# Two graph layers on one core: edge work in units of two 256-edge halves in place of 512-edge items

## The edit

The 512 edges of an item become two halves of 256 edges, each with its own block and its own chunk, so that one unit can serve two blocks. 464 halves make 232 units. The block numbers of a unit's two halves are packed in one table entry, the chunk numbers in another. What was loaded once per item at one offset is loaded once per half, except the codes and marks, which `prepare` now lays out by unit; sums that went to one block go to two. The tables of `prepare` come from indirect gathers of rows of `dst_pad` and `src_pad` in place of 50 counting passes and a product by a choice matrix.

```diff
+HT = 256
+HH = IT // HT
+NCH = -(-E // HT)
+NT = NCH + NB - 1
-NI = (E + NB * (IT - 1)) // IT
+NI = NT // HH
+        def both(eng, row, i, base, each, top):
+            v = eng.value_load(row[0:1, bass.ds(i, 1)], min_val=0, max_val=base * base - 1)
+            return [nc.s_assert_within(k * each, 0, top, skip_runtime_bounds_check_because="the tables hold no more")
+                    for k in (v % base, v // base)]
...
# prepare: GpSimd gathers, in place of sides() on ScalarE and choose() on TensorE
+                        for t, v, k in ((got_dst, dst_pad, 0), (got_next, dst_pad, 1), (got_src, src_pad, 0)):
+                            for g in range(GT):
+                                nc.gpsimd.indirect_dma_start(
+                                    out=t[:, g, 0:HT], out_offset=None, in_=v[0:EP].rearrange("(n e) -> n e", e=HT),
+                                    in_offset=bass.IndirectOffsetOnAxis(ap=chunk_i[:, k, g:g + 1], axis=0)).then_inc(s_got, 16)
+                        for g in range(STEPS):
+                            low(pool, g - 2)
-                        for k in range(6):
-                            sides(k)
...
# layer 0, SyncE
-            off = sp.value_load(items_row[0:1, bass.ds(i * 2, 1)], min_val=0, max_val=OFF_MAX)
-            row = sp.value_load(items_row[0:1, bass.ds(i * 2 + 1, 1)], min_val=0, max_val=NB * P)
+            rows = both(sp, blocks_row, i, BLOCKS, P, NB * P)
-            sp.dma_start(lo_t[:, s, 0:IT], mark_d[bass.ds(off, IT)].partition_broadcast(P)).then_inc(ld[s], 16)
-            sp.dma_start(fd_t[:, s, :], dst_d[0][bass.ds(row, P), :]).then_inc(ld[s], 16)
+            sp.dma_start(lo_t[:, s, 0:IT], mark_d[bass.ds(i * IT, IT)].partition_broadcast(P)).then_inc(ld[s], 16)
+            for h in range(HH):
+                sp.dma_start(fd_t[:, s, h, :], dst_d[0][bass.ds(rows[h], P), :]).then_inc(ld[s], 16)
...
# layer 0, TensorE (the same split at L1227 for layer 1)
-            for k in range(3):
-                last = nc.tensor.matmul(A[b][:, :], fd_t[:, s, k * C:(k + 1) * C], oht[:, g, :], ...)
+            for h in range(HH):
+                mine_of = slice(h * HT, (h + 1) * HT)
+                for k in range(3):
+                    last = nc.tensor.matmul(A[b][:, mine_of], fd_t[:, s, h, k * C:(k + 1) * C], oht[:, g, mine_of], ...)
+            if after(i, 1):
+                pe.wait_ge(acc_scaled, i)
-                last = nc.tensor.matmul(accp[b][:, 0:2 * C], oh_e[:, b, j, :], we_t[:, b, j, :],
-                                        start=(j == 0), stop=(j == TJ - 1), skip_group_check=True)
+                last = nc.tensor.matmul(accp[b][:, j // (TJ // HH), :], oh_e[:, b, j, :], we_t[:, b, j, :],
+                                        start=(j % (TJ // HH) == 0), stop=((j + 1) % (TJ // HH) == 0), skip_group_check=True)
...
# layer 0, VectorE: one add for each half
-            nc.vector.tensor_tensor(mine, mine, accp[s % 2][:, 0:2 * C].rearrange("p (k c) -> p k c", k=2),
-                                    ALU.add).then_inc(acc_done, 1)
+            if h == 0:
+                dve.wait_ge(acc_scaled, i + 1)
+            else:
+                dve.wait_ge(acc_begun, i + 1)
+            nc.vector.tensor_tensor(sums[h], sums[h], accp[s % 2][:, h, :].rearrange("p (k c) -> p k c", k=2),
+                                    ALU.add).then_inc((acc_begun, acc_done)[h], 1)
...
# layer 1, SyncE
-            off = sp.value_load(items_row[0:1, bass.ds(i * 2, 1)], min_val=0, max_val=OFF_MAX)
-            row = sp.value_load(items_row[0:1, bass.ds(i * 2 + 1, 1)], min_val=0, max_val=NB * P)
+            rows = both(sp, blocks_row, i, BLOCKS, P, NB * P)
+            offs = both(sp, chunks_row, i, CHUNKS, HT, EP - HT)
-            sp.dma_start(lo_t[:, s, :], code_d[bass.ds(off, IT)].partition_broadcast(P)).then_inc(ld[s], 16)
-            sp.dma_start(pd_t[:, s, :], dst_d[1][bass.ds(row, P), :]).then_inc(ld[s], 16)
-            for t in (OF_H, OF_A):
-                sp.dma_start(in_t[t, s, :], ea32[:, bass.ds(off, IT)]).then_inc(ld[s], 16)
-            sp.dma_start(in_t[OF_SH, s, :], ea16[:, bass.ds(off, IT)]).then_inc(ld[s], 16)
+            sp.dma_start(lo_t[:, s, :], code_d[bass.ds(i * IT, IT)].partition_broadcast(P)).then_inc(ld[s], 16)
+            for h in range(HH):
+                there = slice(h * HT, (h + 1) * HT)
+                sp.dma_start(pd_t[:, s, h, :], dst_d[1][bass.ds(rows[h], P), :]).then_inc(ld[s], 16)
+                for t in (OF_H, OF_A):
+                    sp.dma_start(in_t[t, s, there], ea32[:, bass.ds(offs[h], HT)]).then_inc(ld[s], 16)
+                sp.dma_start(in_t[OF_SH, s, there], ea16[:, bass.ds(offs[h], HT)]).then_inc(ld[s], 16)
...
# aggregation: all four scalings on ScalarE, two sums, two adds
-            OWN = [TJ - 1 + s % 2 for s in range(U)]
+            OWN = [TJ for s in range(U)]
-            at = dve.value_load(items_row[0:1, bass.ds(i * 2 + 1, 1)], min_val=0, max_val=NB * P)
+            rows = both(dve, blocks_row, i, BLOCKS, P, NB * P)
-            nc.vector.tensor_tensor(mine, mine, accp[s % R][:, :], ALU.add).then_inc(acc_done, 1)
+            for h in range(HH):
+                sums = acc1[:, bass.ds(rows[h], C)]
+                if h:
+                    dve.wait_ge(acc_begun, i + 1)
+                nc.vector.tensor_tensor(sums, sums, accp[s % R][:, h, :], ALU.add).then_inc((acc_begun, acc_done)[h], 1)
```

More of the change, by code:

```diff
@@ L42 @@
 NO_NODE = NP + P
+BELOW, ABOVE = -1, P
 CODE = (127 + 76) * P
+FAR_EDGE = 1 << 20
 U = 8
@@ L47 @@
 LAPS = NI // U
-assert (NO_NODE + CODE) // P < 255 and NI == 2 * P and LAPS % 2 == 0 and P < EP // IT <= 2 * P
-assert NI % U == 0 and NBT % 2 == 0 and (OFF_MAX + IT) <= EP
+PAIRS_OF_LAPS = -(-LAPS // 2)
+CHUNKS, BLOCKS = 512, 64
+assert NI * HH == NT and NI % U == 0 and NI % QUADS == 0 and NBT % 2 == 0
+assert (CODE + ABOVE) // P < 255 and NCH <= CHUNKS and NB <= BLOCKS and NO_NODE < FAR_EDGE
 def item(lap, u, d=0, turn=U):
@@ L375, in prepare @@
[L375 to L386, removed]
+                bias = free[:, 0:3 * C]
+                ends_i = sb("pr_ends_i", [P, GT, 2], I32, st)
+                ends = sb("pr_ends", [P, GT, 2], F32, st)
                 edge = sb("pr_edge", [P, NBT], F32, st)
-                side = sb("pr_side", [P, NBT], F32, st)
+                side = sb("pr_side", [P, GT, 2, NB], F32, st)
@@ L389, in prepare @@
                 ones = sb("pr_ones", [P, P], F32, st)
[L390 to L396, removed]
+                line = sb("pr_line", [P, 6, NB], F32, st)
@@ new lines, in prepare @@
+                ge = sb("pr_ge", [P, GT, NB], F32, st)
+                gx = sb("pr_gx", [P, GT, NB], F32, st)
+                half = sb("pr_half", [P, GT, 2], F32, st)
+                chunk_i = sb("pr_chunk_i", [P, 2, GT], I32, st)
+                base = sb("pr_base", [P, GT], F32, st)
+                back = sb("pr_back", [1, NT, 2], F32, st)
+                got_src = sb("pr_got_src", [P, GT, HT], I32, st)
+                got_dst = sb("pr_got_dst", [P, GT, HT + 1], I32, st)
+                got_next = sb("pr_got_next", [P, GT, HT], I32, st)
@@ L397, in prepare @@
+                near = sb("pr_near", [P, GT, HT], F32, st)
+                source = sb("pr_source", [P, GT, HT], F32, st)
+                flag = sb("pr_flag", [P, GT, HT], F32, st)
+                code_i = sb("pr_code_i", [P, GT, HT], I32, st)
+                code = sb("pr_code", [P, GT, HT], BF16, st)
+                mark = sb("pr_mark", [P, GT, HT], BF16, st)
+                mine_i = sb("pr_mine_i", [P, 1], I32, st)
                 stats = sb("pr_stats", [P, 3, NBT], F32, st)
-                s_in = sem("pr_in", st)
@@ L426, in _ @@
                     def _(sp):
-                        for k, v in enumerate((before, here)):
-                            sp.dma_start(v[:, :], dst_pad[k:k + EP].rearrange("(p q) -> p q", q=EQ)).then_inc(s_in, 16)
+                        sp.wait_ge(s_const, 1)
+                        borders = dst_pad[0:EP].rearrange("(n e) -> n e", e=HT)[:, 0:2]
+                        sp.dma_start(ends_i[:, 0:FULL, :], borders[0:FULL * P, :].rearrange("(g p) k -> p g k", p=P)).then_inc(s_ends, 16)
+                        sp.dma_start(ends_i[0:LEFT, FULL, :], borders[FULL * P:NCH, :]).then_inc(s_ends, 16)
                         for k in range(2):
@@ L440, in _ @@
[L440 to L453, removed]
+                        sp.wait_ge(s_half, 1)
@@ new lines, in _ @@
+                        sp.dma_start(halves_d[0:WHOLE * P, :].rearrange("(g p) k -> p g k", p=P), half[:, 0:WHOLE, :]).then_inc(s_half_out, 16)
+                        sp.dma_start(halves_d[WHOLE * P:NT, :], half[0:TAIL, WHOLE, :]).then_inc(s_half_out, 16)
+                        sp.wait_ge(s_half_out, 32)
+                        sp.dma_start(back[:, :, :], halves_d.rearrange("(a t) k -> a t k", a=1)).then_inc(s_back, 16)
+                        for g in range(STEPS):
+                            store_rows(sp, g)
```

(111 more changed lines are left out.)

229 lines of the change are left out of this document (81 added, 148 removed).

## The computation

```python
def layer0(feat, ...):                     # 4 heads of 32 channels
    f_src, f_dst, f_v = feat @ W_src.T + b_src, feat @ W_dst.T + b_dst, feat @ W_v.T + b_v
    a = f_src[src] + f_dst[dst]
    e = jnp.where(a >= 0, a, 0.2 * a)
    sa = edge_softmax(e, dst)              # per channel, over the edges of one destination
    return segment_sum(f_v[src] * sa, dst)
def layer1(x, edge_attr, edge_sh, ...):
    h = silu(silu(edge_attr @ fc1 + b1) @ fc2 + b2)
    msg = silu(x[src] @ W_node * (h @ fc3 + b3) + edge_sh @ W_sh)
    alpha_in = concatenate([x[src, :64], x[dst, :64], edge_attr])
    a = silu(silu(alpha_in @ aW1 + ab1) @ aW2 + ab2) @ aW3 + ab3
    alpha = softmax(a, axis=0).mean(axis=1)      # over all edges, 8 heads
    out = x + segment_sum(msg * alpha, dst) @ W_out
    return layernorm(out)
h = relu(layernorm(x));  x = x + layer0(h, ...)
h = relu(layernorm(x));  x = x + layer1(h, ...)
```

## The kernel as it stood

| what | value |
|---|---|
| median of 3 runs | 3560.11 us (3554.31 to 3572.47) |
| profiled execution, its own time | 3550.91 us |
| span of its profile | 3549.0 us |
| mean granted TensorE clock | 0.953 of full speed |
| PE busy | 2820.5 us (79%) |
| DVE busy | 2527.7 us (71%) |
| POOL busy | 2086.3 us (59%) |
| ACT busy | 2042.0 us (58%) |
| last VectorE operation of `prepare` | at 149.84 us |
| first load of `layer1_edges` by SyncE | at 1678.07 us |
| L505, 50 passes of ScalarE in `prepare` | 49.6 us busy |

### Profiler output for the unedited kernel

One profiled execution on the slowest core, in us unless ns is written; L12 is line 12 of the kernel. 1 busy time (PEld: TensorE's weight loads), 2 busy tenths in 40 slices (PEclk: granted clock), 3 DMA queues, 4 the chain that ended last, 5 costly groups with the idle time before them and its releaser, 6 DMA issues. The chain is left out here.

```text
span 3549.0 us, 77412 instructions
## 1 busy us (share of the span) xinstructions
PE 2820.5 (79%) x17156; PEld 1992.3 (56%) x17380; DVE 2527.7 (71%) x4445; ACT 2042.0 (58%) x4527; POOL 2086.3 (59%) x2160
## 2 busy tenths in 40 slices
PE   1577777777777777734999999999999999958885
PEld 0355555555555555522566666666666666647774
DVE  5699999999999999984445444544544454467776
ACT  6355555555555555544555555555555555568885
POOL 0277777777777777712667767767767677600001
PEclk9899999999999999977999999999999999989998
DMA  3545444444444444414777777777777777646662
GB/s 71 173 143 147 142 141 142 140 142 144 143 140 144 143 144 144 130 37 123 203 203 219 212 203 215 217 205 212 218 206 211 208 217 210 199 130 204 200 203 84
DMA packets 391736, 595.69 MB, mean 168 GB/s; under 512 B 73317, under 2 KB 237855, under 8 KB 391682
## 3 DMA queue, kind: packets, MB, share of 16 engines
q0 software_dynamic: 98304, 268.57, 26.6%
q1 hardware_dynamic: 242626, 247.55, 25.0%
q10 hardware_dynamic: 50752, 78.99, 6.5%
HBM read 501.15 MB, written 93.68 MB: 168 GB/s over the span
## 5 line engine op out<-in xcount | busy, mean ns | idle before, releaser
L1202 POOL DMA_INDIRECT l_G<-rows_d,l_sidx x1024 | 1005.4, 982 | 427.7 <-issue 282.1
L807 POOL DMA_INDIRECT l_G<-rows_d,l_sidx x1024 | 1011.3, 988 | 330.7 <-issue 305.0
L1330 ACT ACTIVATE l_h<-l_H,l_cols 128x512 f32<-128x512 f32 x512 | 350.8, 685 | 608.5 <-PE l_H L1237 588.8
L875 PE MATMUL l_accp<-l_we,l_ohe 128*128 128x256 f32 x2048 | 493.0, 384 | 0.0
L831 PE MATMUL l_A<-ident,l_G 128*128 128x128 f32 x1024 | 173.0, 293 | 370.9 <-DVE l_oht L978 323.6
L1394 DVE TENSOR_TENSOR big<-l_SC,l_b 128x512 f32<-128x512 f32 x256 | 177.1, 692 | 399.4 <-PE l_SC L1266 397.4
L875 PEld LDWEIGHTS l_accp<-l_we,l_ohe 128*128 128x128 f32 x2048 | 376.6, 194 | 42.0
L831 PEld LDWEIGHTS l_A<-ident,l_G 128*128 128x128 f32 x1024 | 112.3, 145 | 470.7 <-DVE l_oht L978 231.4
L1266 PEld LDWEIGHTS l_SC<-big,l_h 128*128 128x128 f32 x2048 | 265.2, 192 | 148.9 <-issue 148.9
L1556 PE MATMUL ag_accp<-ag_msg,ag_pick 128*128 128x128 f32 x2048 | 286.4, 287 | 73.7 <-ACT ag_msg L1540 32.8
L903 ACT ACTIVATE l_qe<-l_A 128x512 f32<-128x512 f32 x256 | 153.3, 599 | 318.9 <-PE l_A L834 210.9
(11 more groups left out here) (182 smaller groups left out, 5759.5 us busy)
## 6 DMA issues: line engine op xcount, KB each, us to landing
msg_d<-l_msg ACTq DMA_DIRECT2D x256, 256.0 KB, 2.2
ag_msg<-msg_d SPq DMA_DIRECT2D x256, 256.0 KB, 2.8
l_G<-rows_d,l_sidx POOLq DMA_INDIRECT x2048
l_lo<-mark_d SPq DMA_DIRECT2D x256, 128.0 KB, 2.9
l_lo<-code_d SPq DMA_DIRECT2D x256, 128.0 KB
l_in<-in_ea_dram SPq DMA_DIRECT2D x512, 64.0 KB
l_fd<-dst_d SPq DMA_DIRECT2D x256, 96.0 KB, 3.4
l_pd<-dst_d SPq DMA_DIRECT2D x256, 96.0 KB
```

What stands on the lines that cost most here:

```text
L807: nc.gpsimd.indirect_dma_start(out=G[:, s, j, :], out_offset=None, in_=rows_d[0][:, :], in_offset=bass.IndirectOffsetOnAxis(ap=sidx[:, hal ...
L875: last = nc.tensor.matmul(accp[b][:, 0:2 * C], oh_e[:, b, j, :], we_t[:, b, j, :], start=(j == 0), stop=(j == TJ - 1), skip_group_check=True)
L1202: nc.gpsimd.indirect_dma_start(out=G[:, s, j, :], out_offset=None, in_=rows_d[1][:, :], in_offset=bass.IndirectOffsetOnAxis(ap=sidx[:, hal ...
L1330: nc.scalar.activation(out_t[:, s % 2, :], in_p[:, :], ACT.Silu, bias=cols[:, col:col + 1]).then_inc(ready, 1)
```

## Forecast, written ahead of the run

VectorE was to limit layer 0 and SyncE to become layer 1's limit. Savings of 50 (layer 0), 57 (layer 1) and 17 (preparation) less 20 (aggregation) gave about 100 us less: 3465 us, range 3385 to 3580.

## Timing with the edit

The edit cost 4.0% of the run time.

The changed kernel takes 3701.83 us, the median of 8 runs (3695.02 to 3708.02), against 3558.99 us for the kernel before (8 runs): 1.0399 times as long, 95% interval 1.0382 to 1.0416. It is slower by 143 us, where 3465 us had been predicted. The profiled execution spans 3704.3 us, 155.3 us more than before.

What follows compares the result with a forecast made beforehand.

Steps and rivals of the forecast that it cites:

- 5.9 us is my estimate: Layer 1: SyncE's cycle per unit, 5.5 us with added loads plus unpacking, becomes the limit; saves about 57 us.
- The strongest way to the other side: Layer 1: unpacking and holding make SyncE's cycle 6.6 us; 105 us more there, kernel about 3610 us.
- 14% given to a slower kernel: Whole kernel: chance 0.14 of being slower by over 0.5%, against 0.77 for faster by over 0.5%.
- TensorE's share: Layer 1: TensorE's columns as before, so 232 units at about 5.65 us would save 115 us.
- Layer 0: VectorE, with a second add, stays the limit: 232 units of 5.6 us against 256 of 5.27 save about 50 us.
- The aggregation: Four scalings on ScalarE, two adds on VectorE behind a longer table read: 1.5 to 1.55 us per unit, loses about 20 us.
- The preparation: Before layer 0: loses the counting passes and the table chain behind them, about 15 to 20 us saved.

## Afterwards

### Why the prediction was wrong

**The main cause.** The changed kernel is slower because in layer 1 SyncE, the queue that issues the loads, became the limit: 6.94 us per unit against 5.57 us before, when TensorE set the pace. 232 units at that pace made layer 1 168 us longer, although 9.4% of the units were gone. It is shown from three sides, each against the 3701.8 us of the changed kernel. With one of SyncE's two table reads per unit left out, and all nine loads kept (of other edges, but as many bytes), TensorE was nearly full again at 5.67 us per unit and the kernel took 3414.5 us. With two pairs of loads merged, the same data, it took 3520.2 us. With 16 increments of a bookkeeping semaphore fewer per turn of SyncE's loop it took 3583.3 us. The DMA engines were not the limit: without the table read they moved 227 GB/s, in as many packets, where the changed kernel moved 185.

**The step that failed: "5.9 us is my estimate" for SyncE's cycle.** The prediction named the right engine and sized it wrong: 6.94 us measured. 3.62 us of old cycle and 1.88 us of added loads made 5.5 us, and 0.4 us were put on top for the unpacking. In the first units of the stage, where the rows before had been read too, the first three cycles measured 5.63 to 5.69 us and the first seven 5.94 us on average, so for that place the sum was sound. Two things that it did not hold came on top. In the loop the ordinary cycle, seven in eight, is 6.43 us on average; between the last load of a unit and the first of the next 2.3 us pass there, in place of 1.5 in the first units. The first units, with constant addresses and no waits for a free buffer, take 5.63 us at least; the last units, with constant addresses and the waits, 5.84; and the loop, where addresses also come from the loop's register, 6.13. The price was read where the work is lighter. And once per turn of eight units there is a cycle of 10 to 12 us, which adds about 0.5 us per unit. Going from 8 to 16 units per turn made it half as frequent and took 75 us off; dropping 16 increments per turn made it vanish and took 118 us off. No row of the kernel before could show this, as its loop, with 40 loads per turn in place of 72, had no such cycle: from 2000 to 3000 us the instruction queue moved nothing there. The Trainium skill, "Runtime: NRT & Kernel Launch", section "Instruction fetch mechanics", says that a taken branch to code outside the pages held makes the sequencer fetch it before it goes on; the trace agrees in kind, with 71 packets of the instruction queue in 800 us and some 4 us lost at each jump back. Which size or place decides is open: adding 16 increments to the kernel with merged loads brought no stall back.

**The strongest way to the other side** had been named as a cycle of 6.6 us, which would take 105 us more in layer 1 and end at 3610 us. That is what happened, only further: 6.94 us. Its grounds, the unpacking and the waits, bear at most on the ordinary cycle of 6.43 us; the jump back stood nowhere in the prediction. The 14% given to a slower kernel was too little for a cycle that was a sum of many small pieces read in one spot, where 0.25 us per unit more than the estimate were enough to use up the gain of the stage, (5.57 x 256) / 232 being 6.15 us.

**TensorE's share was right.** That layer 1 would save 115 us if TensorE stayed the limit: without the one table read the stage took 1346 us against 1468 before, 122 us less. Splitting three products of 512 columns into six of 256 cost at most 0.1 us per unit (5.67 against 5.57, with SyncE's cycle about level at 5.59).

**Layer 0 was right.** A second add per unit on VectorE, 5.6 us for 5.27, with the table read hidden: measured 5.60 us, and 47 us saved for the 50 forecast, the node tables included.

**The aggregation was mis-sized.** About 20 us of loss was forecast, at 1.5 to 1.55 us per unit; it lost 71 us at 1.73. VectorE's second add waits 0.19 us for the first, and 0.24 to 0.29 us pass before the first, where the packed table is read. With one sum and one add the stage took 307.5 us in place of 421.1, at ScalarE's pace of 1.25 us. So ScalarE's fourth scaling, which had been counted as part of the loss, cost nothing beside it.

**The preparation gained 37 us, not 15 to 20.** The first projected rows were added at 54.0 us in place of 82.6. Two things make up nearly all of these 28.6 us: the norm starts at 14.05 us in place of 19.47, as its input no longer stands behind two loads of the whole list of destinations, and between its end and the first row there are 4 us (49.6 to 54.0) in place of 26 (56.3 to 82.6) of waiting for the counting passes and of table arithmetic. Only the second had been counted, below its size. This was read from the two timelines and not tried alone. The other 9 us lie between the first rows and the first load, and what saved them was not looked for.

Stage by stage the forecast was 104 us of gain and the two profiles show 155 us of loss, 259 us apart: 225 of these lie in layer 1 and 51 in the aggregation, and the preparation gave 20 back.

### What to carry to other kernels

When a change adds small loads or table reads per step, add up the issuing queue's whole cycle per step (issues, table reads, address arithmetic, waits) from a stretch of the loop itself, and compare it with the step of the engine that is now the limit; a queue that does not count as busy can take over the pace unseen. Look at the length of every engine's loop body too, since a body that has grown can cost microseconds at each jump back. Work that is saved per step on the limiting engine is worth only the distance to the next limit.

### What the runs showed of the hardware that had not been expected

- A table read with its unpacking and register work costs SyncE more than a load: 0.7 to 0.8 us per unit (5.66 against 4.95 us without it over the first three cycles, 5.94 against 5.16 over the first seven), while an issue with its gap takes 0.45 to 0.6 us. The Trainium skill, "DMA: Bandwidth & Descriptors", section "Issuing engines are not separate DMA queues", calls the time to initiate a DMA usually small beside the DMA itself. Each issue is short here too (mostly 0.33 to 0.40 us), but nine with their gaps take 4.1 us of a 6.2 us cycle, and the cycle set the pace.
- One load of 64 rows issues in 0.56 to 0.62 us, where two of 32 rows take 0.80 us together: merging saved about 0.2 us of issue, not half, and two such merges took 0.2 to 0.3 us from the cycle of the first units (5.63 to 5.41 us for the shortest).
- The jump back of SyncE's loop cost some 4 us per turn with 72 loads, and 0.3 to 0.5 us with the same loads and 16 increments fewer, or with 56 loads and 16 increments more (the eighth cycle beside the mean of the other seven).
- TensorE's mean granted clock in layer 1 was 0.91 of full speed where it waited for loads, a mixture of its two levels of 1.2 and 2.4 GHz. It was 0.99, the upper level nearly throughout, before and in the run without the table read, where TensorE was busy 97%. As that run changed SyncE's work alone, the lower clock is a result of the waiting and not its cause.
